# Two layers of attention and experts on one core: first expert layer in blocks of 128, its row addresses in a table, buffers released one step earlier

## The chip, the cores and the metric

The kernel runs on one core of a Trainium2 chip. The metric is the device time of one execution in microseconds (us). The core has five engines with a program each: TensorE (PE in the profile, PEld its weight loads), VectorE (DVE), ScalarE (ACT), GpSimd (POOL) and SyncE (SP), which here only issues DMA transfers. They meet at semaphores alone.

## The reference

4096 tokens of 128 numbers pass two layers. Each layer normalises its input, computes an attention `s` and a mixture of experts `g` on it, and adds `s * silu(g)` to the input. What the change touches is the first layer's experts, a little of the second's, and the start:

```python
probs = softmax(flat @ gate_W)                      # 4096 tokens, 8 experts
topk_w, topk_idx = top_k(probs, 2);  topk_w = topk_w / topk_w.sum(-1)
out = 0.5 * gelu(flat @ shared_W + shared_b)
for e in range(8):
    h = gelu(flat @ W1[e] + b1[e])                  # 128 -> 512
    out = out + combine[:, e:e + 1] * (h @ W2[e] + b2[e])
x = x + s * silu(layernorm(out) * gamma + beta)
# second layer: an attention over features, then 4 experts with top 2
```

## The kernel before

**Stages.** At the start four transfers bring the 4096 tokens (32 groups of 128 on the partitions, in four chunks `x0` to `x3`), VectorE takes their statistics (L1459, finished by a chain of 18 small instructions, L1466 to L1455) and a loop over 16 batches projects them. Then comes the first attention, 16 batches, in which the routing is computed in pieces between VectorE's other work and GpSimd scatters every token's row twice (top 2) into `xg_dram`, sorted by expert. Then the first experts, the second layer's attention with some dense expert tiles beside it, the second layer's routed experts, and the output.

**First experts.** 8192 rows sorted by expert are worked in 40 tiles of two blocks of 128 rows. A tile has one expert, so each expert's last tile is padded; before, tiles are also cut between the early and the late half of the tokens, so that the early half's results are complete at tile 22 (`NJA` = 23). For each tile SyncE loads the rows (`load_rows`, `work<-xg_dram`, 130 KB, 2 buffers) and the expert's weights (`load_weights`, `work<-in_wcat`, 578 KB, 4 buffers `wb`). TensorE transposes the rows (L985), multiplies up (L963, `up`) and, one tile later, down (L974, `down`). Its order is up of tile j+1, transposes of j+2, down of j. ScalarE takes the gelu (L1330). VectorE copies the transposed rows and the rows' numbers and weights (`copy_rows`, L1882, L1888, L1889) and then writes the result in two steps (`outputs`): adds the bias, which stands at the end of the weight buffer (L1913), and multiplies by the row's weight (L1916). GpSimd scatters the result to `yg_dram` by two transfers for each tile (L743). A weight buffer is reloaded when the second step (semaphore `y`) of the tile that used it is done. Tiles 0 to 23 are in loops of four, each of which also reloads a chunk of `x`; the last 16 are unrolled.

**Beside the last tiles.** `beside_experts(j)` puts work on the early half of the tokens behind the outputs of tile j on VectorE: adding both choices (`add_choices`) and the shared expert (`add_shared`), statistics (`gate_stats`), a chain that finishes them (`finish_half`), gamma and beta (`gamma_beta`), the product with the attention and the sum (`add_gated`), statistics again (`row_stats`), and a second finishing chain. ScalarE's part is `normalise_gate` and `silu`. The second chain ends with `x1` for the first half, for which the second layer's first instructions wait (`normalised`, L1215). The results come back by `fetch(q, k)` (512 KB each, L557), which stand in SyncE's program behind `stored_through`, a wait for the scatters. Behind the last tile SyncE loads four dense experts' weights (L591).

**Tables.** Which expert a tile belongs to is computed on VectorE with all tiles along the free axis (128x320 for 40 tiles by 8 experts) and kept in `widx`; SyncE reads it with a load into a register behind its wait for the buffer (L529). The rows of a tile of the first layer have a fixed address, tile number times 256. The second layer already has three one-block tiles (9, 13 and 17) and a table `ridx` of row addresses.

Of the kernel before, what the change touches and what calls it, by code (L numbers as in the profile page):

```python
# [6 lines left out]
NB, S, D = 16, 256, 128  # L7
P = 128
T = NB * S // P
# [13 lines left out]
NWB = 4  # L23
# [28 lines left out]
SINGLES = E1 - 1  # L52
PAIRS = (TOK - TD * P) * TOPK // TS
NBLK = SINGLES + 2 * PAIRS
NJ0, NJ1 = -(-tiles_for(E0, TOK) // NWB) * NWB, SINGLES + PAIRS
LONELY = (9, 13, 17)
SPANS = ((0, 2), (2, 5), (5, 7))
FIRST = (0, TD)
DENSE = (0, NDJ)
NJA = tiles_for(E0, TA * P)  # L60
NJB = tiles_for(E1, (MID1 - TD) * P) + SINGLES
NFULL = LONELY[0]
assert NFULL <= -(-((MID1 - TD) * P * TOPK - E1 * (TS - 1)) // TS) and LONELY[-1] < NJB


def blocks_of(l, j):

    return 1 if l and j in LONELY else 2


def place_of(j):

    before = sum(s < j for s in LONELY)
    return before if j in LONELY else SINGLES + j - before


def first_block(j):

    at = place_of(j)
    return at if at < SINGLES else SINGLES + 2 * (at - SINGLES)  # L80
# [6 lines left out]

NPART = 3
LIMITS = E1 + NPART * E1
SHIFTED, NEVER = 100.0, 1000.0  # L90
LOOPED = (-(-NJA // NWB), NJ1 // NWB)
NSLOT = max(NJ0, NJ1) * TS
EMPTIES = [-(-n // (P * 4)) for n in (NJ0 * TS, (NBLK + 2) * P)]
# [93 lines left out]
def build(nc, x, wpack, vectors, shb, relb, wcat0, wcat1, out):  # L187
# [6 lines left out]
    xg_dram = [nc.dram_tensor(f"xg_dram{l}", [EMPTIES[l] * P * EROWS, XW], fp32, kind="Internal").ap() for l in range(2)]  # L194
    yg_dram = [nc.dram_tensor(f"yg_dram{l}", [TOPK * TOK + (NJ0, NJ1)[l] * TS, D], fp32, kind="Internal").ap() for l in range(2)]

    ctx = ExitStack()
    with ctx:  # L198
# [44 lines left out]
        jidx = sb("jidx", [P, NSLOT // TS])  # L243
# [19 lines left out]
        ecnti = sb("ecnti", [P, 2 * E0], i32)  # L263
        elim = sb("elim", [P, 2 * E0])
        ejm = sb("ejm", [P, max(NJ0 * E0, NJ1 * LIMITS)])
        ejf = sb("ejf", [P, NSLOT // TS])
        ejg = sb("ejg", [P, NSLOT // TS])
        shift = sb("shift", [P, T])
        cw = sb("cw", [P, TD * E1])
        widx = sb("widx", [P, NSLOT // TS], i32)  # L270
        ridx = sb("ridx", [P, NJ1], i32)
# [76 lines left out]
        s_w, s_wf = sem("weights_loaded"), sem("weights_folded")  # L348
# [48 lines left out]
        NW = 7  # L397
# [4 lines left out]
        def _(sp):  # L402
            sp.dma_start(ext_sb[:, S - 1 - MAXREL:S + MAXREL], relb).then_inc(s_relb, 16)
            xv = x.rearrange("(t p) d -> p t d", p=P)
            for c in range(4):
                sp.dma_start(x_sb[:, c * 8:c * 8 + 8, :], xv[:, c * 8:c * 8 + 8, :]).then_inc(s_x[c], 16)
            for dst, src in ((packed[:, 0:3 * D], wpack[:, 0:3 * D]),
                             (packed[:, 3 * D:2 * D + VGS], wpack[:, 4 * D:4 * D + E0 + D]),
                             (packed[:, 2 * D + VGS:3 * D + VGS], wpack[:, 3 * D:4 * D]),
# [3 lines left out]
            sp.dma_start(more[:, 2:4], wpack[:, WPACK - 5:WPACK - 3].rearrange("(h d) i -> d h i", d=DK)).then_inc(s_w, 16)  # L413

# [15 lines left out]
            def store_empty(l, n):  # L430
                xe = xg_dram[l].rearrange("(c p r) w -> c p (r w)", p=P, r=EROWS)
                for c in range(emptied[l], emptied[l] + n):
                    sp.dma_start(xe[c], empty[:, :]).then_inc(s_xgz[l], 16)
                emptied[l] += n
# [34 lines left out]
            sp.wait_ge(s_c, 11)  # L469
# [32 lines left out]
            for l, nj in enumerate((NJ0, NJ1)):  # L502
                m = moe[l]
                xgv = xg_dram[0][0:NJ0 * TS, :].rearrange("(j s p) w -> j p s w", s=2, p=P)
                wcat = (wcat0, wcat1)[l]

                def load(j, v):
                    u = v % 2

                    load_rows(j, u)  # L510
                    load_weights(j, v)

                def load_rows(j, u):
                    sp.wait_ge(m["T"], j + 1)
                    sp.wait_ge(m["ids"], j + 1)
                    if l:
                        n = blocks_of(1, j)
                        row = sp.value_load(ridx[0:1, place_of(j):place_of(j) + 1], min_val=0, max_val=NBLK * P)
# [1702 lines left out]
```

## Time and profile before

| | |
|---|---|
| median of 3 runs | 840.56 us (838.78 to 841.07) |
| profiled execution | 842.58 us, of which the trace's span is 840.8 us |
| TensorE's mean granted clock | 0.944 of full speed |
| busy share of the span | TensorE 84%, VectorE 66%, ScalarE 57%, GpSimd 54% |
| stages (us of the span) | start to 43; attention to 364; first experts to 528; second attention with dense tiles to 700; second experts and the end |

The profiled execution lies 2 us above the median of the runs. Shares are means over stages with different limits; which engine ends a stage is read from the windows and waits of that stage.

### The profile page before, as it was taken

The numbers are of one execution on the slowest core, as the hardware profiler recorded it, in microseconds if no ns is written. First come the engines' busy times: TensorE is split into PE (matmuls) and PEld (weight loads), VectorE is DVE, ScalarE is ACT, GpSimd is POOL, SyncE is SP. The second block draws the span as 40 slices with busy tenths as digits, with TensorE's granted clock in tenths as the row PEclk, the third lists the DMA queues.
The fourth block names the chain that finished last, engine by engine and source line by source line (L and its number), as shares of the span: only waits on it lengthen the run. The fifth ranks groups of instructions, "written<-read, shape, count | busy, mean of one in ns | idle before, by whom it ended". The sixth has DMA issues, their size and how long they took to land. (4 is left out here: it accounts for less than half of the span.)

```text
span 840.8 us, 17034 instructions
## 1 busy us (share of the span) xinstructions
PE 706.3 (84%) x5311; PEld 484.5 (58%) x5311; DVE 557.2 (66%) x1306; ACT 481.1 (57%) x915; POOL 454.9 (54%) x399
## 2 busy tenths in 40 slices
PE   2887888898999999799999898999969578999880
PEld 1751232333333333379889787898858367888770
DVE  7989999888888888533343568367357474543254
ACT  2764677777778787845455365786701144534340
POOL 7922446888888988655444444200055652544451
PEclk9997999999999999989999999999977599999995
DMA  7874531222223221347878956700012312777846
GB/s 226 250 223 136 166 103 55 89 88 77 90 70 93 88 82 62 108 141 222 254 244 248 302 176 190 204 1 2 1 39 89 114 40 58 216 219 230 271 134 190
DMA packets 96461, 117.44 MB, mean 140 GB/s; under 512 B 10552, under 2 KB 72296, under 8 KB 96408
## 3 DMA queue, kind: packets, MB, share of 16 engines
q1 hardware_dynamic: 88376, 100.22, 40.5%
q0 software_dynamic: 8032, 16.58, 5.6%
q8 instruction: 25, 0.41, 0.2%
q14 instruction: 28, 0.23, 0.1%
HBM read 82.30 MB, written 34.32 MB: 139 GB/s over the span
## 5 line engine op out<-in xcount | busy, mean ns | idle before, releaser
L743 POOL DMA_INDIRECT yg_dram<-work x135 | 134.8, 998 | 160.9 <-DVE work L1916 134.2
L1330 ACT ACTIVATE work<-wide,work 128x256 f32<-128x256 f32 (+1 forms) x324 | 129.9, 469 | 131.2 <-PE wide L963 122.0
L1482 DVE TENSOR_REDUCE work<-wide 128x4 bf16<-128x1024 f32 x128 | 155.8, 1226 | 18.6 <-PE wide L840 9.8
L974 PE MATMUL wide<-work 128*128 128x128 f32 x1272 | 155.3, 276 | 0.0
L974 PEld LDWEIGHTS wide<-work 128*128 128x128 f32 x1272 | 149.5, 192 | 1.0 <-ACT work L1330 0.3
L963 PE MATMUL wide<-xT,work 128*128 128x256 f32 (+1 forms) x552 | 132.8, 384 | 15.2 <-issue 9.9
L963 PEld LDWEIGHTS wide<-xT,work 128*128 128x128 f32 x552 | 99.5, 193 | 30.4 <-issue 17.3
L704 POOL TENSOR_TENSOR work<-work,biasT 128x1024 f32<-128x1024 f32 x32 | 75.7, 2366 | 47.6 <-ACT work L1268 47.0
L704 POOL TENSOR_TENSOR yy<-yy,biasT 128x1024 f32<-128x1024 f32 x32 | 75.7, 2366 | 29.0 <-ACT yy L1268 28.7
L1275 ACT ACTIVATE yy<-yy 128x1024 f32<-128x1024 f32 x64 | 67.4, 1055 | 26.3 <-DVE yy L1787 26.3
L834 PE MATMUL wide<-biasA,turnb 128*128 128x512 bf16 x256 | 79.3, 392 | 3.2 <-DVE work L1482 2.9
L1275 ACT ACTIVATE work<-work 128x1024 f32<-128x1024 f32 x64 | 67.4, 1053 | 15.4 <-DVE work L1787 15.4
L867 PE MATMUL wide<-work 49*128 49x256 bf16 x512 | 50.6, 276 | 24.5 <-DVE work L1787 6.9
L696 POOL DMA_INDIRECT xg_dram<-bufB,sloti x64 | 63.3, 989 | 13.8 <-issue 12.5
L696 POOL DMA_INDIRECT xg_dram<-bufC,sloti x52 | 50.3, 968 | 35.5 <-issue 12.8
L1882 DVE COPY xT<-wide 128x256 f32<-128x256 f32 x69 | 28.7, 417 | 60.0 <-PE wide L985 42.6
L1913 DVE TENSOR_TENSOR work<-wide,work 128x256 f32<-128x256 f32 x69 | 28.8, 417 | 45.9 <-PE wide L974 44.8
L867 PEld LDWEIGHTS wide<-work 49*128 49x128 bf16 x512 | 14.8, 94 | 69.0 <-issue 16.4
L840 PE MATMUL wide<-work 48*128 48x256 bf16 x512 | 51.0, 278 | 0.0
L840 PEld LDWEIGHTS wide<-work 48*128 48x128 bf16 x512 | 14.6, 94 | 56.1 <-issue 56.1
L1787 DVE TENSOR_TENSOR yy<-wide,biasT 128x1024 f32<-128x1024 f32 x32 | 39.1, 1221 | 9.8 <-PE wide L867 9.8
L692 POOL TENSOR_SCALAR bufC<-tokf 128x13 f32<-128x13 f32 (+1 forms) x3 | 1.1, 356 | 76.4 <-DVE rt L1598 74.9
(315 smaller groups left out, 1210.6 us busy)
## 6 DMA issues: line engine op xcount, KB each, us to landing
work<-in_wcat SPq DMA_DIRECT2D x73, 578.0 KB
xg_dram<-empty SPq DMA_DIRECT2D x35, 260.0 KB, 2.8
work<-xg_dram SPq DMA_DIRECT2D x66, 130.0 KB
stk_dram<-yy SPq DMA_DIRECT2D x16, 384.0 KB, 3.4
work<-stk_dram SPq DMA_DIRECT2D x64, 96.0 KB
work<-stk_dram SPq DMA_DIRECT2D x64, 64.0 KB
yy<-yg_dram SPq DMA_DIRECT2D x8, 512.0 KB, 6.6
biasT<-ext_dram SPq DMA_DIRECT2D x8, 384.0 KB
```

The lines of the kernel that those rows point to most:

```text
L696: g.indirect_dma_start(out=xg_dram[l], out_offset=bass.IndirectOffsetOnAxis(ap=sloti[k][:, t:t + 1].bitcast(u32), axis=0), in_=xn_sb[l][:, ...
L704: g.tensor_tensor(sc, sc, bass.AP(tensor=bt.tensor, offset=bt.offset + S - 1, ap=[list(bt.ap)[0], [4 * BW, 2], [P, 2], [-1, S]]), ALU.add) ...
L743: g.indirect_dma_start(out=yg_dram[l], out_offset=bass.IndirectOffsetOnAxis(ap=yid[v][:, s_:s_ + 1].bitcast(u32), axis=0), in_=yb[u][:, s_ ...
L834: mm(into[:, e * 2 * S:(e + 1) * 2 * S], turnb[:, :], bass.AP(tensor=b_.tensor, offset=b_.offset, ap=[list(b_.ap)[0], [P, 2], [1, S]]), st ...
L840: last = mm(into[:, (2 * e + c) * S:(2 * e + c + 1) * S], qst[u][pair_rows(e, TROWS), place(t), qt * P:(qt + 1) * P], kst[u][pair_rows(e, ...
L867: last = mm(PB[:, (2 * e + k) * S:(2 * e + k + 1) * S], kst[u][pair_rows(e), place(t), k * P:(k + 1) * P], qst[u][pair_rows(e), place(t), ...
L963: last = mm(HP[u][c // 2][:, (c % 2) * TS:(c % 2) * TS + n * P], wb[v][:, c * P:(c + 1) * P], rows, start=True, stop=True)
L974: last = mm(YP[u][:, s_ * D:(s_ + 1) * D], hb[u][:, c, s_ * P:(s_ + 1) * P], wb[v][:, HID + c * D:HID + (c + 1) * D], start=(c == 0), stop ...
L1275: A(scores[t], scores[t], ACT.Exp).then_inc(a["E"], 1)
L1330: A(hb[u][:, c, 0:n * P], bank[2 + 2 * u + c // 2][:, (c % 2) * TS:(c % 2) * TS + n * P], ACT.Gelu, bias=wb[v][:, bc:bc + 1]).then_inc(m[" ...
L1482: V.tensor_reduce(nmax[:, :, 2 * place(t):2 * place(t) + 2].rearrange("p c e -> p e c"), into[:, :].rearrange("p (e c k) -> p e c k", e=2, ...
L1787: V.tensor_tensor(scores[t].rearrange("p (e j q) -> p e j q", e=2, j=2), wide[2][:, :].rearrange("p (e j q) -> p e j q", e=2, j=2), bass.A ...
```

## The change

The first layer's experts get what the second layer's had: 7 tiles of one block (0, 4, 8, ... 24) and 32 of two, 39 in all with 71 blocks instead of 80. Each expert is padded to 128 rows instead of 256. Rows no longer have fixed places, so both the row address and the expert come from a table. The table is now computed with one tile on each partition (`look_up`, `keep_tiles`, in both layers, in place of the wide tables), written to DRAM and read back on one partition by two transfers. A buffer `wb` is released at `yb`, the first output step, in both layers, and the register load stands ahead of the wait. The early half is complete at tile 26 (`NJA` = 27), and the pieces beside stand at tiles 29 to 38 instead of 26 to 37. At the start the order of the loads and of VectorE's first work is changed.

```diff
-NJ0, NJ1 = -(-tiles_for(E0, TOK) // NWB) * NWB, SINGLES + PAIRS
-LONELY = (9, 13, 17)
-NJA = tiles_for(E0, TA * P)
-LOOPED = (-(-NJA // NWB), NJ1 // NWB)
+SINGLES = (E0 - 1, E1 - 1)
+PAIRS = (TOK * TOPK // TS, (TOK - TD * P) * TOPK // TS)
+NJ0, NJ1 = (f + n for f, n in zip(SINGLES, PAIRS))
+LONELY = (tuple(range(0, SINGLES[0] * NWB, NWB)), (9, 13, 17))
+NJA = after_pairs(0, tiles_for(E0, TA * P) - SINGLES[0] // 2)
+LOOPED = (6, NJ1 // NWB)
...
             sp.dma_start(ext_sb[:, S - 1 - MAXREL:S + MAXREL], relb).then_inc(s_relb, 16)
-            for c in range(4):
+            def load_x(c):
                 sp.dma_start(x_sb[:, c * 8:c * 8 + 8, :], xv[:, c * 8:c * 8 + 8, :]).then_inc(s_x[c], 16)
+            load_x(0)
...
                 def load_weights(j, v):
-                    sp.wait_ge(m["y"], j + (DENSE[l] + 1))
-                    c = place_of(j) if l else j
-                    at = widx[0:1, c:c + 1] if isinstance(j, int) else widx[0:1, bass.ds(j, 1)]
-                    row = sp.value_load(at, min_val=0, max_val=((E0, E1)[l] - 1) * P)
+                    at = number(j, v)
+                    row = sp.value_load(entry(j, v, 0)[0], min_val=0, max_val=((E0, E1)[l] - 1) * P)
+                    if isinstance(j, int) and j < NWB:
+                        sp.wait_ge(m["y"], j + (DENSE[l] + 1))
+                    else:
+                        sp.wait_ge(m["yb"], at + (1 - NWB))
                     sp.dma_start(wb[v], wcat[bass.ds(row, P), :]).then_inc(m[f"W{v}"], 16)
+                sp.wait_ge(rou[l]["routed"], 1)
+                sp.dma_start(tiles_dram[l].rearrange("o (j w) -> (o j) w", w=2), tile_at[0:nj, :]).then_inc(rou[l]["routed"], 16)
+                sp.wait_ge(rou[l]["routed"], 17)
+                sp.dma_start(tiles[0:1, 0:2 * nj], tiles_dram[l]).then_inc(rou[l]["routed"], 16)
+                sp.wait_ge(rou[l]["routed"], 33)
...
                     if l == 0 and j == NJA + 3:
                         stored_through(NJA)
-                    if l == 0 and NJA + 3 <= j < NJA + 7:
-                        fetch((j - NJA - 3) // 2, (j - NJA - 3) % 2)
+                        fetch(0, 0)
+                    if l == 0 and NJA + 3 <= j < NJA + 6:
+                        fetch((j - NJA - 2) // 2, (j - NJA - 2) % 2)
...
             def beside_experts(j):
-                if j == NJA + 3:
+                if j == NJA + 2:
                     add_choices(0, 0)
                     add_shared(0)
+                elif j == NJA + 3:
+                    gate_stats(0)
                 elif j == NJA + 4:
-                    gate_stats(0)
-                elif j == NJA + 5:
                     add_choices(0, 1)
                     add_shared(1)
                     gate_stats(1)
-                elif j == NJA + 6:
+                elif j == NJA + 5:
                     finish_half(0, com[0]["stats"])
-                elif j in (NJA + 9, NJA + 10):
-                    gamma_beta(j - NJA - 9)
-                elif j == NJA + 12:
+                elif j in (NJA + 7, NJA + 8):
+                    gamma_beta(j - NJA - 7)
+                elif j == NJA + 9:
                     dve.wait_ge(s_bt, 192)
                     add_gated(0)
                     row_stats(0)
-                elif j == NJA + 13:
+                elif j == NJA + 10:
                     add_gated(1)
                     row_stats(1)
-                elif j == NJA + 14:
+                elif j == NJA + 11:
                     finish_half(0, com[0]["x1"])
...
+            def look_up(l):
+                n = LIMITS[l]
+                st.link(V.tensor_scalar(chosen[:, 0:n], limit[:, 0:n], key, None, ALU.is_le))
+                st.did(V.reduce_sum(nth, chosen[:, 0:n], AX.X))
+                st.link(V.tensor_tensor(limit[:, 0:n], chosen[:, 0:n], steps_[:, 0:n], ALU.mult))
+                st.did(V.tensor_scalar(tile_at[:, 0:1], nth, float(n - 1), None, ALU.min))
+                st.link(V.reduce_sum(moved, limit[:, 0:n], AX.X))
...
+            dve.wait_ge(s_x[0], 16)
+            take_stats(lambda t: x_sb[:, t, :], 0)
+            finish_stats(s_st, 0, 8)
...
-            for q in range(4):
+            for q in range(1, 4):
                 dve.wait_ge(s_x[q], 16)
                 take_stats(lambda t: x_sb[:, t, :], q)
...
-                    dve.wait_ge(s_w, 16 * NW)
-                    st.did(V.tensor_scalar(bqs_c, bq_c, QSCALE, None, ALU.mult))
-                    V.tensor_scalar(wqk1_sb[:, :], wqk1_sb[:, :], nw_c, None, ALU.mult).then_inc(s_wf, 1)
             finish_stats(s_st, 8, T)
             pre_dve(0, E0)
+            V.tensor_scalar(wqk1_sb[:, :], wqk1_sb[:, :], nw_c, None, ALU.mult).then_inc(s_wf, 1)
```

Three places in the programs. First VectorE at the end of the first experts: before, the chain that makes `x1` (its last steps are shown, then `shift`) stands ahead of the outputs of tiles 38 and 39 (L1913, L1916), and `add_choices` of the second half (L1969) follows.

```order
L1453 TENSOR_SCALAR tmpa<-rrms 128x16
L1454 TENSOR_TENSOR rrms<-rrms,tmpa 128x16
L1455 SCALAR_TENSOR_TENSOR rstd<-rrms,rstd 128x16
L1989 SCALAR_TENSOR_TENSOR shift<-mean,rstd 128x16
L1913 TENSOR_TENSOR work<-wide,work 128x256
L1916 TENSOR_TENSOR work<-work 128x256
L1913 TENSOR_TENSOR work<-wide,work 128x256
L1916 TENSOR_TENSOR work<-work 128x256
L1969 TENSOR_TENSOR yy<-yy 128x1024
```

The same place now, from the outputs of tile 37 on (L1943 and L1946 are the two output steps, L2031 and L2032 `add_gated`, L1487 the statistics):

```order
L1943 TENSOR_TENSOR work<-wide,work 128x256
L1946 TENSOR_TENSOR work<-work 128x256
L2031 TENSOR_TENSOR yy<-yy,bufA 128x1024
L2032 TENSOR_TENSOR bufB<-bufB,yy 128x8x128
L1487 BN_STATS stats<-bufB 128x6 x8
L1943 TENSOR_TENSOR work<-wide,work 128x256
L1946 TENSOR_TENSOR work<-work 128x256
L1494 TENSOR_TENSOR tmpb<-stats 128x16
```

All outputs now stand ahead of the chain, and no tile is left behind it.

Second SyncE in the unrolled tiles, with what each instruction waits for. Before, tile 24:

```order
L523 DMA work<-xg_dram0 128x2x130 [waits experts0_ids,experts0_T]
L529 TENSOR_LOAD widx [waits experts0_y]
L529 ISA x2
L530 ISA
L530 DMA work<-in_wcat0 128x1156
```

Now tile 24, a one-block tile (an ISA row is a register or semaphore instruction):

```order
L533 TENSOR_LOAD tiles
L533 ISA x2
L536 ISA [waits experts0_ids,experts0_T]
L536 DMA work<-xg_dram0 128x130
L541 TENSOR_LOAD tiles
L541 ISA x2
L546 ISA [waits experts0_yb]
L546 DMA work<-in_wcat0 128x1156
```

There is one register load more for a tile, both stand ahead of the waits, and the wait for the weight buffer is for `yb` instead of `y`.

## Rows read from the trace of the kernel before

**Rows 1.** Windows of four stretches (us, each engine busy, granted clock, DMA share, GB/s):

```profile
123.27:142.33 19.06, 16.23 (x160) 5.49 (x158) 18.71 (x28) 13.68 (x18) 9.15 (x5) 1.00 0.19 57
372.00:462.75 90.75, 88.62 (x616) 81.97 (x615) 34.69 (x118) 47.03 (x101) 44.47 (x47) 1.00 0.79 239
474.78:528.14 53.36, 46.92 (x312) 42.45 (x311) 41.64 (x138) 29.20 (x68) 24.49 (x24) 0.97 0.65 202
531.57:583.00 51.43, 50.67 (x348) 47.23 (x346) 29.72 (x91) 37.86 (x92) 2.25 (x3) 1.00 0.21 62
```

**Rows 2.** TensorE's waits from 372 to 520 us (total, times, longest):

```profile
PE wide L963 <- issue: 6.5, 7, 2.0
PE wide L963 <- DMA work<-in_wcat: 1.5, 2, 0.8
```

**Rows 3.** TensorE's timeline, up products of tiles 8, 9, 12, 26, 27 (start, us, ...):

```profile
392.36 1.89 PE L963 MATMUL wide<-xT,work 128*128 128x256 f32 x8
...
396.09 1.89 PE L963 MATMUL wide<-xT,work 128*128 128x256 f32 x8
...
408.61 1.99 PE L963 MATMUL wide<-xT,work 128*128 128x256 f32 x8 [0.74 <-DMA work<-in_wcat]
...
462.75 1.89 PE L963 MATMUL wide<-xT,work 128*128 128x256 f32 x8
...
469.11 1.99 PE L963 MATMUL wide<-xT,work 128*128 128x256 f32 x8 [0.76 <-DMA work<-in_wcat]
```

**Rows 4.** TensorE's timeline at the one-block tiles of the second layer:

```profile
751.67 1.06 PE L963 MATMUL wide<-xT,work 128*128 128x128 f32 x8
...
752.78 1.95 PE L974 MATMUL wide<-work 128*128 128x128 f32 x16
754.57 1.89 PE L963 MATMUL wide<-xT,work 128*128 128x256 f32 x8
...
756.52 1.06 PE L974 MATMUL wide<-work 128*128 128x128 f32 x8
```

**Rows 5.** Timeline of SyncE's queue at the first fetch:

```profile
461.94 0.37 SPq L557 DMA_DIRECT2D yy<-yg_dram  x1
...
463.71 0.35 SPq L530 DMA_DIRECT2D work<-in_wcat  x1
```

**Rows 6.** VectorE's timeline at tiles 36 and 37:

```profile
517.90 0.41 DVE L1882 COPY xT<-wide 128x256 f32<-128x256 f32 x1
...
519.15 1.22 DVE L2001 TENSOR_TENSOR yy<-yy,bufA 128x1024 f32<-128x1024 f32 x1
...
524.48 0.18 DVE L1466 TENSOR_TENSOR tmpb<-stats 128x16 f32<-128x16 f32 x1
...
528.06 0.42 DVE L1913 TENSOR_TENSOR work<-wide,work 128x256 f32<-128x256 f32 x1
```

**Rows 7.** TensorE's timeline at both ends of the first experts:

```profile
355.62 1.11 PE L985 MATMUL wide<-ident,work 128*128 128x128 f32 x4
...
364.45 3.15 PE L963 MATMUL wide<-xT,work 128*128 128x256 f32 x8 [0.52 <-DVE bufA L1804]
...
531.57 1.89 PE L963 MATMUL wide<-biasA,work 128*128 128x256 f32 x8
```

**Rows 8.** VectorE's timeline at the start:

```profile
4.16 1.67 DVE L1759 COPY yy<-yy 16x127 f32<-16x127 f32 x1 [4.16 <-issue]
...
6.63 1.62 DVE L1459 BATCH_NORM_STATS2 stats<-bufA 128x6 f32<-128x128 f32 x8
...
21.46 0.17 DVE L1506 COPY lg<-wide 128x16 f32<-128x16 f32 x1
```

**Rows 9.** VectorE's timeline, one small operation of the table:

```profile
148.40 0.18 DVE L1685 TENSOR_SCALAR ejg<-ejf 128x40 f32<-128x40 f32 x1
```

**Rows 10.** Timeline of SyncE's queue ahead of the first experts:

```profile
347.66 0.37 SPq L530 DMA_DIRECT2D work<-in_wcat  x1
```

**Rows 11.** TensorE's waits from 700 to 816 us:

```profile
PE wide L963 <- DMA work<-in_wcat: 1.5, 3, 0.6
```

More of the change, by code:

```diff
@@ L431, in store_empty @@
                 xe = xg_dram[l].rearrange("(c p r) w -> c p (r w)", p=P, r=EROWS)
-                for c in range(emptied[l], emptied[l] + n):
+                for c in range(emptied[l], min(emptied[l] + n, NEMPTY[l])):
                     sp.dma_start(xe[c], empty[:, :]).then_inc(s_xgz[l], 16)
@@ L546, in _ @@
                 else:
-                    sp.wait_ge(rou[1]["routed"], 1)
                     for j in range(NWB):
@@ L617, in _ @@
             st.did(g.memset(empty[:, :], 0.0))
-            for u in range(2):
-                g.memset(kst[u], 1.0).then_inc(s_fill, 1)
             st.did(g.iota(toki[:, :], pattern=[[P, T]], base=0, channel_multiplier=1))
@@ L761, in _ @@
                 normalise(b)
+            for u in range(2):
+                st.link(g.memset(vaug[u], 0.0))
+                g.memset(vaug[u][:, :, :, DK:VPITCH:VCOLS], 1.0).then_inc(A0["init"], 1)
             attend_pool()
@@ L1170, in _ @@
                 act.sem_inc(A1[n], c)
-            act.wait_ge(s_w, 16 * NW)
+            act.wait_ge(s_c, 10)
+            for u in range(2):
+                A(kst[u].rearrange("p t s -> p (t s)"), ones[:, 0:1].broadcast_to([P, H0 // 2 * S]), ACT.Copy).then_inc(s_fill, 1)
+            act.wait_ge(s_w0, 16 * NW0)
             A(wqk_dh[:, :].rearrange("p (i d h) -> p i d h", i=2, d=DK),
               wqk_sb.rearrange("p (i h d) -> p i d h", i=2, d=DK), ACT.Copy).then_inc(s_act, 1)
-            A(et_c, temp_c, ACT.Exp).then_inc(s_act, 1)
             act.wait_ge(s_wf, 1)
@@ L1234, in _ @@
             pre_act()
+            scale_temperature()
             a = A0
@@ new lines, in _, with count_pairs_first @@
+            inside, back, past, rest, near, key, turn2, nth, moved = (cell[:, i:i + 1] for i in range(9))
+            def count_pairs_first():
+                st.did(V.tensor_scalar(ecnti[:, E0:2 * E0], parted, float(P - 1), None, ALU.add))
+                st.link(V.tensor_scalar(ecnti[:, 2 * E0:3 * E0], ecnti[:, 0:E0], 1, None, ALU.logical_shift_right))
+                st.did(V.tensor_scalar(ecnti[:, E0:2 * E0], ecnti[:, E0:2 * E0], P.bit_length() - 1, None,
+                                       ALU.logical_shift_right))
+                st.link(V.tensor_copy(cum[:, E0:2 * E0], ecnti[:, 2 * E0:3 * E0]))
+                st.did(V.tensor_copy(cum[:, 0:E0], ecnti[:, E0:2 * E0]))
+                st.link(V.scalar_tensor_tensor(odd, cum[:, E0:2 * E0], -2.0, blk, ALU.mult, ALU.add))
@@ new lines, in key_tiles_second @@
+            def key_tiles_second():
+                n, last = LIMITS[1], odds[:, E1 - 1:E1]
+                by = shifts[:, E1:n].rearrange("p (h e) -> p h e", e=E1)
+                st.did(V.tensor_scalar(rest, last, -1.0, 2.0 * PAIRS[1] + SHIFTED, ALU.mult, ALU.add))
+                st.did(V.tensor_scalar(past, pidx[:, :], last, None, ALU.is_ge))
+                st.did(V.tensor_scalar(near, pidx[:, :], -SHIFTED, None, ALU.add))
+                st.link(V.scalar_tensor_tensor(by, by, 2.0, mid(begin[:, 0:E1], NPART), ALU.mult, ALU.add))
+                st.did(V.tensor_scalar(back, pidx[:, :], 2.0, -2.0 * SINGLES[1], ALU.mult, ALU.add))
+                st.did(V.tensor_scalar(inside, pidx[:, :], float(SINGLES[1]), None, ALU.is_lt))
+                st.did(V.tensor_tensor(steps_[:, 0:n], shifts[:, 1:n + 1], shifts[:, 0:n], ALU.subtract))
+                st.link(V.scalar_tensor_tensor(near, past, rest, near, ALU.mult, ALU.add))
@@ new lines, in join_keys_second @@
+            def join_keys_second():
+                st.link(V.tensor_tensor(near, near, back, ALU.subtract))
+                st.link(V.scalar_tensor_tensor(key, near, inside, back, ALU.mult, ALU.add))
+            def look_up(l):
[5 more added lines that the diff above has]
+                st.link(V.reduce_sum(moved, limit[:, 0:n], AX.X))
```

456 lines of the change are left out of this document (219 added, 237 removed).

## The prediction

> **What bounds the kernel now.** I first read the windows, stage by stage, to see which engine has no idle time in each; then the timeline of that engine, for the length of one tile; then the waits, for what is nearly late.
>
> In the first experts TensorE is busy for 88.62 of 90.75 us [rows 1], so it is the bound there, at full clock. The starts of two neighbouring up products, 392.36 and 396.09, give 3.73 us for a tile of two blocks [rows 3]. The DMA engines are not far behind, 0.79 busy. One of the few waits is for weights: tile 12 waited 0.74 us, and from tile 9 to 12 the three tiles took 12.52 us instead of 11.19 [rows 3]; a chunk of `x` is reloaded beside them. All of TensorE's waits at the up products from 372 to 520 us are 8.0 us [rows 2].
>
> From 474.78 to 528.14 the bound is mixed: VectorE is busy 41.64 of 53.36 us, TensorE 46.92 [rows 1]. That VectorE matters there follows from the end: the second layer's first up product is at 531.57, and what it needs last is `x1`, complete when the chain begun at 524.48 ends at 528.06 [rows 6, 7]. From 531.57 on TensorE is busy 50.67 of 51.43 us [rows 1], so what moves that start moves all behind it.
>
> The first attention is bound by VectorE where the routing stands beside it: 18.71 us of 19.06 in its third batch [rows 1]. At the start VectorE waits 4.16 us, then has no gap worth naming until its loop at 21.46 [rows 8].
>
> **The start.** VectorE now begins with the statistics of `x0` instead of the copies at 4.16. When `x0` lands the rows don't show. It was there at 6.63 [rows 8], so the start is between 0 and 2.47 us later; I take the middle, 1.2. The scaling of `wqk1`, about 0.4 us by the widths of its neighbours, moves behind the loop, still on VectorE's path, so it neither helps nor costs. The copies are only moved. ScalarE takes over constants that GpSimd filled, in its first microseconds without work. I take +1.0 (0 to 2.5).
>
> **The tables.** They leave four operations on 128x320 and bring the last batch of routing to 40 instructions on at most 25 columns. The nearest row is 0.18 us for 40 columns [rows 9], and linked ones don't overlap: between 0.08 and 0.2 us each, 3 to 8 us against about 4.6 us that the same batch does now. I take 5.6, so +1.0 (-1.5 to +3.5), on an engine that is 98% busy. The two transfers of the table stand in SyncE's queue ahead of the first rows and weights. The weights of tile 0 were issued at 347.66 and the first transposes of rows were at 355.62 [rows 7, 10]: two dependent transfers of a few hundred bytes fit there. Cover gone, they would cost some 4 us.
>
> Start and tables together +2.0 us.
>
> **The tiles.** 80 blocks become 71. What a one-block tile saves is shown where the second layer has one: up 1.06 against 1.89, down 1.06 against 1.95 us, with a transpose less (0.1) 1.83 to 1.87 us [rows 4], that is half of 3.73. A reader may expect less: the Trainium skill, "TensorE: Matmul & The Clock Gate", section "Back-to-back issue gap", gives about 81 ns for a product of 128 columns in a stream with weight loads, against 56 ns alone. By that ratio an estimate for the short up product is 0.4 us more, 2.8 us for seven. The trace does not agree, its short up product takes half.
>
> Up to the outputs of tile 29, where `add_choices` now stands, 53 blocks are done, before it were 54 (27 tiles): -1.87. The first fetch now stands behind, at tile 30. Before, it came ahead of the weights of tile 27 in the queue (461.94, 463.71) [rows 5], and tile 27 came 6.36 us after tile 26 instead of 3.73 [rows 3]: -2.63. Against that stands the density of the loads. A group of four tiles takes TensorE 3 x 3.73 + 1.87 = 13.06 us, while its four weight loads stay. 0.79 of four tiles of 3.73 is 11.8 us of DMA time, minus a block of rows and stores, some 11.3: it fits, with a share of 0.87, and each of the six whole groups may lose between 0 and 1.87. The earlier release gives such loads about 0.45 us (one output step of 0.42, [rows 6]) and the register load's time. I take 0.2 a group, +1.2. Then `add_choices` starts at 474.78 - 1.87 - 2.63 + 1.2 = 471.5.
>
> **From there to `x1`.** I model each tile as the longer of TensorE's 3.73 and VectorE's work: the five small instructions of a tile, 1.25 us from 517.90 to 519.15, or 0.85 where no rows are copied any more, and the pieces behind the tile before [rows 6]. Pieces are 1.22 for each pass over 128x1024, 1.62 for statistics, 3.6 for the chain (524.48 to 528.06) [rows 6, 8]. For before, tiles 27 to 37 and the chain give 3.73, 3.73, 5.35, 4.8, five times 3.73, 5.35, 5.35, 3.6, together 50.6 against 53.4 measured. What the model leaves out is 2.8. For now, tiles 30 to 38 and the chain give 3.73, 3.73, 5.35, 4.8, three times 3.73, 4.9, 4.9, 3.6, together 42.2; with the same 2.8 it is 45.0. The fetch, which is now in this stretch and has two transfers together ahead of the weights of tile 31, adds its wait of 2.6, so 47.6 (45 to 53). So `x1` is at 519.1 instead of 528.1.
>
> Behind the last tile VectorE's chain now has no cover on TensorE. TensorE finished tile 38 some microseconds before, and comes back at a lower clock: after the gaps of the first attention's end an up product took 3.15 instead of 1.89 us [rows 7]. One such product and its neighbours, +1.7 (0 to 3). The second layer's start is then 519.1 + 3.4 (528.14 to 531.57 today) + 1.7 = 524.2, which is 7.3 us earlier.
>
> **The second layer.** The dense phase is bound by TensorE and moves as a whole. In the routed tiles TensorE waits 1.5 us in three waits for weights [rows 11], and the earlier release takes such waits away, with part of the gaps put down to others: -1.5 (-3 to 0). The smaller tables lie beside other work: 0.
>
> **Sum.** 2.0 - 7.3 - 1.5 = -6.8. The profiled execution was 842.58 us, so a like one takes 835.8. It lies 2.0 above the median of the three runs, and the median goes from 840.56 to 833.8 us. What can be told from no change is about 0.3%, 2.5 us.
>
> **Rivals.** (A) *More.* The groups lose nothing, the fetch is hidden, the start costs nothing. `add_choices` is at 470.3, `x1` at 515.3, the start of the second layer at 520.4, 11.2 earlier; with 0.5 for the front and -2 for the second layer -12.7, 828 us. For it: the DMA share leaves room. Against: VectorE is full in the batches that the tables enter.
>
> (B) *The weights become the bound, the other side.* A one-block tile needs the same 578 KB. If the loads come no faster than now, a group still takes four times 3.73, and the shorter tile is spent on a wait. The early half then comes after 30 tiles instead of 27: 474.78 + 3 x 3.73 - 2.63 = 483.3, and `x1` 47.6 later at 530.9. With the front and the second layer +3.3, 844 us. It decides from the time of a group: the gain of 6.8 is used up when each of six groups takes 1.1 us more than I gave, 14.4 us. For it: tile 12's wait although the share is 0.79 in the mean. Against: no tile without an `x` chunk beside it waits.
>
> (C) *The tail gives it back.* The same pieces stand behind fewer tiles. If VectorE has no idle time to lose there, and the fetch is waited for, the stretch stays 53.4 long: `x1` at 524.9, second layer -1.6, in sum -1.1, 839.5 us, no change. For it: two fetches ahead of one weight load. Against: VectorE's idle 11.7 us in that stretch [rows 1].
>
> (D) *Short products don't run in half the time*, the page's rule: the seven up products lose 0.4 each, -4.0, 836.5 us. Rows 4 speak against it.
>
> **Chances.** Forecast (-9 to -4) 0.48, A (below -9) 0.19 and D 0.03 are faster: 0.70. C 0.16 and half of B's price 0.02 lie within 2.5 us: 0.18 the same. B, or a start that costs more than its bounds, 0.12 slower. The range reaches from A, 826, to just short of B, 842.5; the forecast's own is 831 to 837.
>
> **What would show it.** Right: one-block up products of about 0.9 us start to start at tiles 0, 4, ... 24, without a wait of more than some tenths behind them; `add_choices` near 473.5 (471.5 and the front); from there to `x1` 47 to 48 us; TensorE idle ahead of the second layer's first product, near 526. Wrong: waits for `work<-in_wcat` of over 1 us in each group (B); a stretch to `x1` of over 51 us, or a wait for the fetch at `add_choices` (C); the first experts' first product more than 4 us later than now. I'm least sure of the group's loss and of the fetch.

## The result and the profile after

The changed kernel takes 850.56 us (median of 10), the kernel before 839.54 beside it: ratio 1.0137, 95% interval 1.0114 to 1.016, slower by 11 us. Forecast were 833.8 us and faster. In a later comparison it stood at 1.0071 (1.0036 to 1.0106). Both say slower; by how much differs between the two, so sizes below are taken between kernels of one comparison where there is one. Ratios leave out slow runs, those over 1.5% above the fastest of their kernel: one of 12 here, at a granted clock of 0.805, and three of 12 in the first run of all three edits below, where the medians of all runs, 837.47 and 840.66, would give 0.9962 instead of 0.9931.

Windows of the changed kernel: the fourth batch of the first attention, 26 tiles of the first experts (from the up product of tile 3 to that of tile 29), the stretch from the first piece to `x1`, the dense phase. They have the columns of [rows 1] and answer to it, but for the first: that window of [rows 1] runs from the middle of the third batch to the middle of the fourth. The fourth took 19.14 us before (132.77 to 151.91).

```profile
128.95:149.24 20.29, 16.29 (x158) 5.48 (x158) 19.40 (x57) 13.79 (x18) 13.76 (x10) 1.00 0.20 64
376.10:474.71 98.61, 91.25 (x624) 82.31 (x623) 35.04 (x128) 47.02 (x110) 43.94 (x46) 1.00 0.80 236
489.39:534.20 44.81, 31.72 (x218) 28.83 (x216) 37.49 (x121) 23.73 (x53) 21.19 (x20) 0.94 0.57 176
537.68:589.10 51.42, 50.72 (x327) 46.71 (x327) 27.92 (x78) 38.21 (x92) 0.00 (x0) 0.95 0.16 44
```

In the second row TensorE, which had hardly a gap there before, is idle for 7 us of 98.6. The stretch to `x1` is 44.5 us (489.30 to 533.81, when `shift` is done; the window reaches 0.4 past it), shorter than I said, but begins at 489.3 instead of my 473.5. From the outside in:

- The start: VectorE enters its loop at 19.75 instead of 21.46, and the attention's scores begin 3.4 us earlier.
- The first up product is at 360.62, 1.7 us later than before, the third at 372.37, 2.4 later.
- From the up product of tile 2 to that of tile 28 are 98.6 us, as from tile 3 to 29; my sum had 90.2 (20 intervals of 3.73, 6 of 1.87, 1.2 for the groups and 3.2 for the reloads of `x`).
- Between the up products of tiles 30 and 31 lie 9.86 us.
- The second layer's first up product is at 537.68, 6.1 later than before, the second at 542.95, 8.6 later, the end at 850.6, 9.8 later.

**The wait in the loop.** VectorE's waits in the first experts, the kernel before (377 to 475 us) and then the changed one (376 to 478), each with total, times and longest:

```profile
DVE work L1888 <- DMA yg_dram<-work: 23.8, 16, 2.5
```

```profile
DVE work L1919 <- DMA yg_dram<-work: 35.6, 20, 3.6
```

This wait, which I had not priced, is for a scatter to land. VectorE's and then GpSimd's rows of the changed kernel at tiles 13 to 17:

```profile
419.73 0.42 DVE L1910 COPY xT<-wide 128x256 f32<-128x256 f32 x1 [1.73 <-PE wide L1004]
422.60 0.16 DVE L1919 TENSOR_TENSOR work<-work,spare 128x2 int32<-128x2 f32 x1 [2.45 <-DMA yg_dram<-work]
...
422.82 0.42 DVE L1943 TENSOR_TENSOR work<-wide,work 128x256 f32<-128x256 f32 x1
423.28 0.42 DVE L1946 TENSOR_TENSOR work<-work 128x256 f32<-128x256 f32 x1
...
429.04 0.16 DVE L1919 TENSOR_TENSOR work<-work,spare 128x2 int32<-128x2 f32 x1 [2.39 <-DMA yg_dram<-work]
...
430.39 0.42 DVE L1943 TENSOR_TENSOR work<-wide,work 128x256 f32<-128x256 f32 x1 [1.11 <-remote]
430.85 0.43 DVE L1946 TENSOR_TENSOR work<-work 128x256 f32<-128x256 f32 x1
...
437.77 0.42 DVE L1943 TENSOR_TENSOR work<-wide,work 128x256 f32<-128x256 f32 x1
```

```profile
417.36 0.96 POOL L761 DMA_INDIRECT yg_dram<-work  x1 [0.30 <-issue]
418.76 0.96 POOL L761 DMA_INDIRECT yg_dram<-work  x1 [0.45 <-issue]
424.46 0.96 POOL L761 DMA_INDIRECT yg_dram<-work  x1 [4.74 <-DVE work L1920]
425.72 1.03 POOL L761 DMA_INDIRECT yg_dram<-work  x1 [0.30 <-issue]
```

Read it as a ring. Tile 13's second step (423.28, 0.42 us) ends at 423.70; its two scatters begin at 424.46 and 425.72. The row numbers of tile 17 (L1919) take the buffer that tile 13's scatters read, so they wait until 429.04, and the outputs of tile 15 (L1943) stand behind them in VectorE's order. From the end of tile 13's outputs to the start of tile 15's are thus 6.69 us (423.70 to 430.39, the last 1.11 of them for a cause that the profile does not name), and 6.49 to the next (431.28 to 437.77); the outputs themselves add 0.88. So the outputs of the odd tiles, which all have two blocks, start 7.2 to 8.6 us apart from tile 5 on. Two two-block tiles take TensorE 7.46 us, so there the ring nearly fits. A one-block and a two-block tile take 5.60, and a group of four tiles 13.06: two turns of the ring do not fit into that, and the groups took 14.2 to 15.9 us. Late outputs release the weight buffer late, and TensorE waits for weights, 5.2 us in nine waits. Its waits from 372 to 520 us [rows 2] (the second row is the tables and the fetch, below):

```profile
PE wide L981 <- DMA work<-in_wcat: 5.2, 9, 1.3
PE wide L1004 <- DMA work<-xg_dram: 4.9, 2, 4.3
```

**The tables and the fetch.** SyncE's queue ahead of the experts, and TensorE there, in the changed kernel [rows 7, 10]:

```profile
344.06 0.42 SPq L549 DMA_DIRECT2D tiles_dram<-tile_at  x1
347.51 0.23 SPq L551 DMA_DIRECT2D tiles<-tiles_dram  x1
351.12 0.36 SPq L536 DMA_DIRECT2D work<-xg_dram  x1
352.26 0.36 SPq L546 DMA_DIRECT2D work<-in_wcat  x1
```

```profile
357.30 0.69 PE L1004 MATMUL wide<-ident,work 128*128 128x128 f32 x2 [3.40 <-DMA work<-xg_dram]
...
360.62 1.68 PE L981 MATMUL wide<-xT,work 128*128 128x128 f32 x8
```

Two small transfers in a row take 7.06 us from issue to the load behind them, and tile 1's transposes wait 3.40 us. That is the longest such wait: in the five other profiles with the transfers at this place, of kernels described below, it is 0.45 to 1.98 us. The row of the fetch is TensorE's at tiles 30 and 31 [rows 3]:

```profile
478.45 1.89 PE L981 MATMUL wide<-xT,work 128*128 128x256 f32 x8
484.65 0.69 PE L1004 MATMUL wide<-ident,work 128*128 128x128 f32 x2 [4.31 <-DMA work<-xg_dram]
485.13 3.34 PE L992 MATMUL wide<-work 128*128 128x128 f32 x16
488.30 1.89 PE L981 MATMUL wide<-xT,work 128*128 128x256 f32 x8
```

Not the weights are late but the rows of tile 31: their load stands behind the wait for the stores and two fetches. TensorE runs in order, so the down product of tile 29 waits behind these transposes, and with it the tile's outputs and the first piece.

### The profile page after: what moved, and what is told of

It reads as the page before. It is cut to its first block and busy times, and to the rows that moved or that the text cites. A ratio compares the mean times of both kernels' runs of the same rounds, so it can differ in the third digit from the quotient of the medians.

```text
span 850.6 us, 17030 instructions
## 1 busy us (share of the span) xinstructions
PE 701.6 (82%) x5222; PEld 478.5 (56%) x5222; DVE 551.9 (65%) x1333; ACT 480.4 (56%) x913; POOL 443.8 (52%) x386
## 5 line engine op out<-in xcount | busy, mean ns | idle before, releaser
L761 POOL DMA_INDIRECT yg_dram<-work x126 | 126.6, 1005 | 170.6 <-DVE work L1946 120.0
L1358 ACT ACTIVATE work<-wide,work 128x256 f32<-128x256 f32 (+1 forms) x320 | 125.4, 459 | 133.8 <-PE wide L981 121.5
L992 PE MATMUL wide<-work 128*128 128x128 f32 x1200 | 150.5, 279 | 1.6 <-ACT work L1358 1.6
L992 PEld LDWEIGHTS wide<-work 128*128 128x128 f32 x1200 | 144.3, 196 | 2.9 <-ACT work L1358 1.8
L981 PE MATMUL wide<-xT,work 128*128 128x256 f32 (+1 forms) x544 | 128.0, 380 | 13.6 <-issue 6.0
L981 PEld LDWEIGHTS wide<-xT,work 128*128 128x128 f32 x544 | 96.3, 196 | 29.7 <-issue 14.6
L714 POOL DMA_INDIRECT xg_dram<-bufB,sloti x64 | 62.9, 983 | 13.8 <-issue 12.5
L1910 DVE COPY xT<-wide 128x256 f32<-128x256 f32 (+1 forms) x68 | 27.4, 403 | 57.7 <-PE wide L1004 52.2
L1943 DVE TENSOR_TENSOR work<-wide,work 128x256 f32<-128x256 f32 (+1 forms) x68 | 27.4, 403 | 41.9 <-PE wide L992 34.4
L1919 DVE TENSOR_TENSOR work<-work,spare 128x2 int32<-128x2 f32 (+1 forms) x68 | 13.9, 205 | 55.8 <-DMA yg_dram<-work 51.8
```

Source lines behind the costliest of these rows:

```text
L714: g.indirect_dma_start(out=xg_dram[l], out_offset=bass.IndirectOffsetOnAxis(ap=sloti[k][:, t:t + 1].bitcast(u32), axis=0), in_=xn_sb[l][:, ...
L761: g.indirect_dma_start(out=yg_dram[l], out_offset=bass.IndirectOffsetOnAxis(ap=yid[v][:, s_:s_ + 1].bitcast(u32), axis=0), in_=yb[u][:, s_ ...
L981: last = mm(HP[u][c // 2][:, (c % 2) * TS:(c % 2) * TS + n * P], wb[v][:, c * P:(c + 1) * P], rows, start=True, stop=True)
L992: last = mm(YP[u][:, s_ * D:(s_ + 1) * D], hb[u][:, c, s_ * P:(s_ + 1) * P], wb[v][:, HID + c * D:HID + (c + 1) * D], start=(c == 0), stop ...
L1358: A(hb[u][:, c, 0:n * P], bank[2 + 2 * u + c // 2][:, (c % 2) * TS:(c % 2) * TS + n * P], ACT.Gelu, bias=wb[v][:, bc:bc + 1]).then_inc(m[" ...
L1910: V.tensor_copy(xT[u][:, 0:n * P], bank[u][:, 0:n * P]).then_inc(m["xT"], 1)
```

## The experiments

All ratios are to the kernel before on the same chip.

| kernel | ratio | 95% interval |
|---|---|---|
| changed, deeper output buffers | 1.0006 | 0.9964 to 1.0047 |
| before, deeper output buffers | 1.0001 | 0.9969 to 1.0033 |
| changed, tables earlier | 1.0077 | 1.0039 to 1.0115 |
| changed, rows ahead of the fetch | 1.0078 | 1.004 to 1.0117 |
| changed, all three edits | 0.9931 | 0.9899 to 0.9963 |
| before, new start | 0.997 | 0.9945 to 0.9995 |
| before, release at the first step | 0.9999 | 0.9975 to 1.0023 |
| changed, release at the second step | 1.0087 | 1.0054 to 1.0119 |
| before, start + deep + rows | 0.9969 | 0.9938 to 1.0 |
| changed, all three, half of TensorE's work in tiles 34 to 38 | 0.9936 | 0.9908 to 0.9964 |
| changed, again | 1.0071 | 1.0036 to 1.0106 |
| all three but the rows | 0.9961 | 0.9929 to 0.9993 |
| all three but the tables | 0.9974 | 0.994 to 1.0007 |
| all three but the deeper buffers | 1.0032 | 1.0005 to 1.0059 |
| all three, again | 0.9944 | 0.9917 to 0.997 |

**Deeper output buffers.** In the changed kernel:

```diff
+        yb += [take(2 * D).rearrange("p (s d) -> p s d", s=2) for _ in range(2)]
+        yid += [take(2).bitcast(i32) for _ in range(NWB)]
...
-                    elif j >= 2:
-                        dve.wait_ge(m[f"stored{u}"], stored_count(l, u, j))
-                    y = yb[u][:, 0:n, :]
+                    if j >= NYB[l]:
+                        dve.wait_ge(m[f"stored{j % NYB[l]}"], stored_count(l, j % NYB[l], j))
+                    y = yb[u if l else j % 4][:, 0:n, :]
```

> The changed kernel with four output buffers and eight row-number buffers in the first experts instead of two and four (VectorE and GpSimd unrolled there, one semaphore for each output buffer), so that VectorE no longer waits for the scatters of the tile four before. Theory S (the wait for the scatters to land holds VectorE, and with it the second output step, the release of the weight buffers and the next up products): the up products of tiles 2 to 28, 98.6 us apart in the changed kernel, come to about 90 us, VectorE's wait for yg_dram (35.6 us from 376 to 478) goes below 5, and the whole is 7 to 9 us faster than the changed kernel, about 842. Theory W (the weights' transfers are the bound, as the rival B said): the stretch stays within 1 us of 98.6, the waits for in_wcat stay, 849 to 851 in all.

Tiles 2 to 28 took 91.3 us (366.49 to 457.81). VectorE's list of waits from 366.4 to 457.9 no longer has the scatters; the two largest are now for TensorE:

```profile
DVE work L1946 <- PE wide L1002: 23.8, 20, 2.2
DVE xT L1920 <- PE wide L1014: 11.9, 9, 3.0
```

Theory S holds, theory W doesn't: the weights are the same, and TensorE's waits for them in these tiles fall to 2.9 us in three waits. The edit also unrolls the loops of VectorE and GpSimd. What VectorE idles for no cause that the profile names (`issue`) is much the same with the loop and without it, 4.8 us from 376 to 478 and then 5.1 us from 366.4 to 457.9, so the unrolling is not what was gained. The edit deepens the output buffers and the row-number buffers together; which of the two alone would do is not shown. The same edit in the kernel before, with `stored` counted in the same way:

> The kernel before with the same deeper buffers in the first experts. Theory S: the scatters' wait was already there (23.8 us from 377 to 475) and cost the 0.8 to 1.3 us in each group of four tiles that I put down to the reload of x; the up products of tiles 8 to 24, 62.9 us apart, come to 59.7 to 60.5, and the whole is 3 to 5 us faster than before, about 835 to 837. Theory W or the reload of x: the stretch stays within 0.5 us, no difference.

Tiles 8 to 24 came 61.4 us apart instead of 62.9 (392.51, 453.88), less than theory S said, and the time did not change. With two-block tiles the ring was nearly covered: 23.8 us of waiting cost some 1.5. The same wait costs nothing that the time shows, or 7 us, depending on what runs beside it.

**Tables earlier.** The two transfers are issued between the attention's last loads:

```diff
+            sp.dma_start(tiles_dram[0].rearrange("o (j w) -> (o j) w", w=2), tile_at[0:NJ0, :]).then_inc(rou[0]["routed"], 16)
             place_maxima(NB - 2, 0, 1)
             place_maxima(NB - 1, 1, 0)
+            sp.wait_ge(rou[0]["routed"], 17)
+            sp.dma_start(tiles[0:1, 0:2 * NJ0], tiles_dram[0]).then_inc(rou[0]["routed"], 16)
```

> The changed kernel with the two table transfers of the first layer moved ahead: the first is issued before the last maxima of the attention, the second between them. Theory T (the two dependent transfers, 7.1 us from issue to the first load of rows, made TensorE's second transposes wait 3.4 us): the first up product comes 3 to 3.5 us earlier and the whole is 2 to 3.5 us faster than the changed kernel, 847 to 848.5. Rival (something else holds the rows, or the gain is taken up by the scatters' wait behind): under 1 us.

The first up product came at 357.66 and the third at 369.40, 3.0 us earlier each than in the profile of the changed kernel. The wait for rows is gone here and in the five other profiles with this edit. But the third up product is not earlier over all of them: it starts at 366.5 to 372.4 us in the six profiles without the edit, and at 366.5 to 372.1 in the six with it. Other things hold it as well: in the changed kernel three small operations of VectorE took 1.76, 1.81 and 2.22 us (354.14, 358.36 and 360.10) that take some 0.15 us later on, and TensorE's granted clock was 0.52 from 356 to 362 us; no run tells why the operations took that long. The time can't be set beside the changed kernel's, which was not in this comparison; the leave-one-out runs below do that.

**Rows ahead of the fetch.**

```diff
                     if l == 0 and j == NJA + 3:
+                        load_rows(j + 1, (j + 1) % NWB)
                         stored_through(NJA)
```

> The changed kernel with the load of rows of tile 31 moved ahead of the wait for the stores and of the two fetches; its weights stay behind. Theory F (the rows behind the fetches hold the transposes of tile 31, and these stand ahead of the down product of tile 29 in TensorE's order): the up products of tiles 30 and 31 come 5 to 7 us apart instead of 9.86, the outputs of tile 29 3 to 6 us earlier, the whole 2 to 5 us faster. Rival (the fetch itself is waited for by the first piece, or the weights behind it): the first piece on the early half waits instead, under 1 us.

Tiles 30 and 31 came 8.0 apart instead of 9.86, more than the 5 to 7 that I expected, as tile 31 now waited 4.10 us for its weights. The first piece started at 483.31 instead of 489.30. The same caution as above on the time.

**All three, and each left out.**

> The changed kernel with all three edits: deeper output buffers, table transfers moved ahead, rows of tile 31 ahead of the fetch. Theory S, T and F are three different waits in a row on one path, so their gains (about 10, 4 and 4 us as measured alone) add up: 833 us, some 0.7% faster than the kernel before. Rival (they are the same slack: with the scatters' wait gone the others are taken up by VectorE's tail): within 2 us of the deep buffers alone, 839 to 841.

The sum of edits is faster than both kernels, 0.9931 and again 0.9944.

> The changed kernel with the earlier tables and the rows ahead of the fetch, but two output buffers. Theory S: the wait for the scatters costs 7 to 9 us, the largest of the three: 7 to 9 us slower than all three edits together, near or above the kernel before. Rival W: within 2 us of them.

> The changed kernel with the deeper output buffers and the rows ahead of the fetch, the table transfers ahead of the first rows again. If they stand on the path as the profile shows: 2.5 to 3.5 us slower than all three edits together. Rival (the attention's end holds the third tile anyway): within 1 us.

> The changed kernel with the deeper output buffers and the earlier tables, the rows of tile 31 behind the fetches again. If the rows behind the fetches cost what the profile shows (up products of tiles 30 and 31 9.6 us apart instead of 7.3, with part of it then waited for at the first piece): 1 to 3 us slower than all three edits together. Rival (the fetch is waited for anyway): within 1 us of them.

> All three edits again, on the same chip as the three that leave out one: 0.993 of the kernel before, and faster than each of the three.

Beside 0.9944, leaving out the deeper buffers costs 0.0088, 7.4 us; the tables 0.003, 2.5 us; the rows 0.0017, 1.4 us. Only the first of these stands clear of the intervals, and the profiles bear it out: from tile 2 to tile 28 it takes 98.6 to 100.2 us in the six profiles of blocks of 128 with two output buffers, 91.3 to 94.5 in the six with four. For the rows the profiles show the step, though the time does not: tiles 30 and 31 are 9.3 to 11.1 us apart in the six without this edit, 7.2 to 8.0 in the six with it. For the tables neither shows a cost: without that edit alone the second layer starts at 526.18, with all three at 527.71. Together they are 11.3 us, and 0.9944 + 0.0135 = 1.0079 is about where the changed kernel itself stood (1.0071).

With all three TensorE waits for weights at tile 31 instead of for rows:

```profile
469.23 1.89 PE L1000 MATMUL wide<-xT,work 128*128 128x256 f32 x8
476.52 3.68 PE L1000 MATMUL wide<-xT,work 128*128 128x256 f32 x8 [3.40 <-DMA work<-in_wcat]
```

The stall became smaller, 7.29 instead of 9.86 us, and no longer holds the down product of tile 29: the first piece starts at 473.97, close to my 473.5. Now VectorE waits behind the first piece instead, 4.06 us for the transposes of tile 31, and the stretch to `x1` takes 49.8 us (473.97 to 523.82) instead of 44.5. So part of what came earlier is given back.

**The start and the release alone.**

The start's lines of the change, put into the kernel before (order of the first loads, `take_stats` and the first chain ahead of the copies, the scaling of `wqk1` behind `pre_dve`):

> The kernel before with the new start alone (order of the first loads, VectorE's first work on the statistics, the ones filled on ScalarE). In the changed kernel's profile the first attention's scores began 3.4 us earlier. Theory (VectorE's first 22 us are a chain of their own, and what leads to the experts moves with it): 3 to 3.5 us faster, about 836. Rival (what comes earlier waits again at the first load of weights or at the scatters): under 1 us.

0.997: 2.5 us of the 3.4 arrive, with an interval of 0.4 to 4.6.

The release in the kernel before:

```diff
-                    sp.wait_ge(m["y"], j + (DENSE[l] + 1))
...
+                    if isinstance(j, int) and j < NWB:
+                        sp.wait_ge(m["y"], j + (DENSE[l] + 1))
+                    else:
+                        sp.wait_ge(m["yb"], j + (1 - NWB))
```

> The kernel before with the release of the weight buffers at the first output step and the register load ahead of the wait, in both layers, and nothing else. My prediction gave that 0.45 us and a register load for each tile, 1.5 us in the second layer. If weights were the bound of a tile: 2 to 4 us faster. If the scatters or TensorE are: within 1.5 us.

No difference. My 0.45 us a tile had little to pay for in the kernel before, which waited 1.5 us for weights in the first experts and 1.5 in the second [rows 2, 11].

And taken back in the changed kernel:

```diff
-                    if isinstance(j, int) and j < NWB:
-                        sp.wait_ge(m["y"], j + (DENSE[l] + 1))
-                    else:
-                        sp.wait_ge(m["yb"], at + (1 - NWB))
+                    sp.wait_ge(m["y"], at + (DENSE[l] + 1))
```

> The changed kernel with the release of the weight buffers at the second output step again (the register load stays ahead of the wait). Theory S: what delays the release is that both output steps wait behind the scatters, so 0.45 us later each costs at most 0.45 us for each of the 23 tiles that now wait for weights: 0 to 6 us slower, 851 to 856. If the release were not on the path: no difference.

> The changed kernel once more, to stand beside the others on the same chip: 1.4% slower than the kernel before, 850 to 852 us; with the release at the second output step it was 0.9% slower in another comparison, and this tells whether that was the chip or the release.

1.0087 with the old release and 1.0071 with the new one, in two comparisons: no difference that can be told. The release shows neither as a cause of the loss nor as a gain.

**What the removed blocks are worth.** In the kernel with all three edits TensorE leaves out the second block of tiles 34 to 38:

```diff
+                    n = 1 if l == 0 and isinstance(j, int) and 34 <= j < 39 else n
```

> The changed kernel with all three edits, in which TensorE works only the first of two blocks in tiles 34 to 38 (up and down; the second block's results are what an earlier tile left, the other engines and the transfers do all they did). This leaves out 9.3 us of TensorE's work behind the start of the pieces. If VectorE's pieces are the bound there: the second layer's start moves by less than 1 us, and the ratio stays within 0.3% of 0.9931. If TensorE still counts there: 3 to 9 us faster.

TensorE's up products, all three edits first, then with five halved tiles, from tile 33 to the second layer:

```profile
485.77 1.89 PE L1000 MATMUL wide<-xT,work 128*128 128x256 f32 x8
...
500.76 1.89 PE L1000 MATMUL wide<-xT,work 128*128 128x256 f32 x8
...
508.94 1.89 PE L1000 MATMUL wide<-xT,work 128*128 128x256 f32 x8
527.71 3.62 PE L1000 MATMUL wide<-biasA,work 128*128 128x256 f32 x8
```

```profile
486.12 1.89 PE L1000 MATMUL wide<-xT,work 128*128 128x256 f32 x8
...
499.37 1.06 PE L1000 MATMUL wide<-xT,work 128*128 128x128 f32 x8
...
508.37 1.13 PE L1000 MATMUL wide<-xT,work 128*128 128x128 f32 x8 [1.11 <-issue]
527.26 3.03 PE L1000 MATMUL wide<-biasA,work 128*128 128x256 f32 x8
```

9.3 us less of TensorE's work, and the stretch is 41.1 instead of 41.9 us; the time is the same. From tile 34 on TensorE's work does not set the pace, and what is saved there becomes idle time of TensorE.

> The kernel before, with its 40 two-block tiles, and the edits that helped: deeper output buffers, rows of tile 27 ahead of the wait for the stores and the fetch, and the new start. It has no one-block tiles, no tables, no later release. If the nine removed blocks are worth nothing in the end, since the early half needs 47 blocks instead of 46 and the rest stands beside VectorE's pieces: 0.5 to 0.8% faster than before, like the changed kernel with all edits (0.9931). If the removed blocks are worth the 8 us that VectorE's fewer tiles gave in the model: only 2 to 4 us faster than before, 0.996.

The two-block kernel with the start, the deeper buffers and the moved rows comes to 0.9969. That is nearer to what I expected if the removed blocks count (0.996) than if they don't (0.992 to 0.995), but its interval overlaps with those of 0.9931 and 0.9944, so whether the blocks add the rest stays open. The profiles show no gain by them in the first experts: the second layer starts at 527.36 here, and at 527.71 and 528.88 in two profiles with the blocks removed and all edits. By the second up product the two-block kernel is ahead, 530.17 against 532.27 and 534.00: TensorE still works until 525.05 there and starts at full clock, 1.89 us for the first product against 3.62.

## Why the prediction was wrong

- **The start**: I gave +1.0; it was -1.7 at the loop. I charged VectorE with the later start and held the edge copies for only moved. The first took 1.67 us at 4.16 [rows 8], and takes 0.20 where it now stands.

```profile
4.91 1.64 DVE L1487 BATCH_NORM_STATS2 stats<-bufA 128x6 f32<-128x128 f32 x8 [4.91 <-DMA bufA<-in_x]
...
9.92 0.20 DVE L1793 COPY yy<-yy 16x127 f32<-16x127 f32 x1
...
19.75 0.17 DVE L1534 COPY lg<-wide 128x16 f32<-128x16 f32 x1
```

- **The tables on VectorE**: +1.0 forecast; the fourth batch grew from 19.14 to 20.29 us, and from the start of the first batch to the end of the fifth the lead shrank from 3.4 to 2.4. Right.
- **The tables' transfers**: "two dependent transfers of a few hundred bytes fit there". They did not: I set them against the first weights' 8 us, though the rows of tiles 0 and 1 stand behind them in the same queue with little to spare. In six profiles the rows of tile 1 were 0.45 to 3.40 us late for TensorE. What that is worth in the time is not shown: 2.5 us by the medians, within the intervals, and no later third tile.
- **The length of a one-block tile**: right, 1.06 to 1.15 us for its up product at full clock instead of 1.89. By the estimate in the prediction from the Trainium skill, "TensorE: Matmul & The Clock Gate", section "Back-to-back issue gap", it would have been some 0.4 us longer; this trace does not agree either.
- **"0.2 a group, +1.2"**: this is the step that failed most. I asked whether DMA engines could carry the weights and read a wait of TensorE, not VectorE's own. The 23.8 us that VectorE waited for scatters were in the view of waits. I ought to have asked what that ring allows when two tiles take 5.60 instead of 7.46 us. Measured, 8.4 us more than I gave. Rival B named the place and even the length of a group, four times 3.73 or 14.9 us, where 14.2 to 15.9 were measured. But it held the weights for the cause, and they were the last of the ring; that its length fits is chance. Its 844 us leave out the 1.7 for the clock that the forecast has; with it B comes to some 5 us slower than before, where 11 were measured.
- **The fetch**: I had its wait inside the stretch to `x1`, 2.6 us. It came ahead of the first piece with 6.1 (9.86 less 3.73), because rows, not only weights, queue behind it.
- **From the first piece to `x1`**: without the fetch my model gave 45.0, measured 44.5 (489.30 to 533.81). Right as long as the stall stands ahead of the stretch; with all three edits it stands inside, and 47.6 forecast compare with 49.8 measured.
- **The clock behind the tail**: said +1.7. TensorE was idle 8.73 us and came back at the lower level, 3.62 us for a product of 1.89. The granted clock was 0.53 from 537.68 to 543 us, almost all of it at the lower of its two levels (1.2 and 2.4 GHz), and 1.00 from 543 to 589. The second product followed after 5.27 us instead of 2.81, so 2.5.

```profile
524.20 2.05 PE L992 MATMUL wide<-work 128*128 128x128 f32 x16 [1.60 <-ACT work L1358]
534.97 1.26 PE L1065 MATMUL wide<-ident,bufC 128*128 128x128 f32 x4 [8.73 <-ACT bufC L1242]
...
537.68 3.62 PE L981 MATMUL wide<-biasA,work 128*128 128x256 f32 x8
```

- **The second layer**: -1.5 forecast. From the second to the last routed tile 103.37 us instead of 104.78, so -1.4. But the first routed product came at the lower clock (3.75 us instead of 1.97; granted 0.81 from 700 to 716 us), 2.0 lost, which I had not thought of. Why the clock was lower there, no run tells. From the second layer's first product to the end the profiles of the changed kernel and its variants take 306 to 318 us, so neither size is more than one execution's.
- **What the change is worth at best**: I counted -1.87 ahead of the first piece and the rest behind. The early half needs 47 blocks (27 tiles, 7 of one block) where it needed 46; all that is saved lies behind it, beside VectorE's pieces. In the halved tiles, leaving out five more blocks brought nothing there; that the ten blocks which the change itself removes behind the first piece bring nothing is argued from that, not shown.

My span was 834.0; measured 850.6. Of the 16.6 us between, 11.4 had come by the second layer's first product (8.4 from the groups, 6.1 from the fetch, less 2.6 that I had counted elsewhere, the rest small and of both signs), and 5.2 behind it (2.5 and 2.0 for the two products at the lower clock, the rest small).

## What to carry to other kernels

Before making a tile shorter, list every ring that closes over its buffers, with the engines and landings in it, and set each against the new period, not only the engine that bounds the old one. A wait on an engine that is not the bound is the margin that you are about to spend. In an in-order queue, count what stands behind the inserted instruction: two tiny dependent transfers and one fetch each held a load of rows, and behind the fetch the rows held another tile's product.

## What the runs showed of the hardware

A copy of 16x127 took 1.67 us on VectorE at 4.16 us of the span and, in the changed kernel, 0.20 us at 9.92; no run tells why. Two dependent transfers of 312 bytes each took 6.5 to 7.1 us from the first issue to the next load, in six profiles. In the changed kernel's first experts VectorE, waiting for a scatter of 128 rows, went on 2.3 to 4.9 us after the scatter's issue instruction had ended (426.75 to 429.04, 390.51 to 395.37).
